# Two reads of one PSUM tile moved ahead in ACT's and DVE's order of work

**Profiler page.** The page is one execution under the profiler, slowest core; times in us unless marked ns, Lnnn a source line. Parts: engine busy times, 40 slices in busy tenths (PEclk is TensorE's granted clock), DMA queues, the critical chain, the costliest instruction groups (busy, mean ns, idle before and its releaser), DMA issues. The chain is left out here.

```text
span 476.6 us, 5646 instructions
## 1 busy us (share of the span) xinstructions
PE 424.9 (89%) x1854; PEld 344.8 (72%) x1854; DVE 387.0 (81%) x528; ACT 273.8 (57%) x327; POOL 250.1 (52%) x114
## 2 busy tenths in 40 slices
PE   7297759989999799998999799998999899999890
PEld 7175648867888688877888688877888688886760
DVE  6966995779868897788878797788977798788766
ACT  2355447644685449654684647664486547853461
POOL 2446543578246945469337764469346682455022
PEclk9589989997999889997999979997999979999996
DMA  7243315212262124412261213522162122521011
GB/s 258 79 142 96 102 62 175 88 49 85 89 222 72 62 88 136 165 52 88 83 206 63 88 53 121 179 88 74 58 218 90 57 75 88 178 88 46 0 44 44
DMA packets 21422, 48.23 MB, mean 101 GB/s; under 512 B 2080, under 2 KB 11040, under 8 KB 21280
## 3 DMA queue, kind: packets, MB, share of 16 engines
q1 hardware_dynamic: 21408, 48.05, 31.0%
HBM read 43.85 MB, written 4.19 MB: 101 GB/s over the span
## 5 line engine op out<-in xcount | busy, mean ns | idle before, releaser
L526 ACT CAST a_hi<-a_f 128x1024 fp32r<-128x1024 f32 x64 | 67.1, 1049 | 125.7 <-DVE a_f L696 125.7
L696 DVE TENSOR_TENSOR a_f<-a_f,adj_ring 128x1024 f32<-128x1024 f32 x64 | 118.9, 1858 | 24.2 <-ACT a_f L520 24.0
L701 DVE TENSOR_TENSOR a_lo<-a_f,a_hi 128x1024 fp32r<-128x1024 f32 x64 | 83.3, 1301 | 47.5 <-ACT a_hi L526 47.3
L1041 POOL TENSOR_TENSOR d_lo<-d_f,d_hi 128x1038 fp32r<-128x1038 f32 x24 | 66.0, 2752 | 89.1 <-ACT d_hi L545 89.1
L520 ACT ACTIVATE a_f<-ps_s 128x1024 f32<-128x1024 f32 x64 | 65.3, 1020 | 35.5 <-PE ps_s L301 35.5
L345 PE MATMUL ps_c<-d_hi,w_hi 128*128 128x512 f32 x184 | 76.6, 417 | 2.0 <-DVE w_lo L930 1.4
L345 PE MATMUL ps_c<-d_lo,w_hi 128*128 128x512 f32 x184 | 77.9, 423 | 0.0
L345 PE MATMUL ps_c<-d_hi,w_lo 128*128 128x512 f32 x184 | 76.9, 418 | 0.0
L1037 POOL TENSOR_TENSOR d_f<-h_f 128x1038 f32<-128x1038 f32 x24 | 66.5, 2770 | 10.4 <-ACT h_f L538 9.7
L1022 POOL TENSOR_TENSOR rstd<-rstd,neg_half 128x8 f32<-128x8 f32 (+1 forms) x9 | 19.5, 2172 | 56.7 <-DVE rstd L850 56.7
L314 PE MATMUL ps_n<-a_hi,msg_hi 128*128 128x512 f32 x128 | 42.8, 417 | 5.3 <-DVE a_lo L701 5.3
(11 more groups left out here) (200 smaller groups left out, 851.9 us busy)
## 6 DMA issues: line engine op xcount, KB each, us to landing
adj_ring<-adjT_in SPq DMA_DIRECT2D x64, 512.0 KB, 3.3
x_f<-xT_in SPq DMA_DIRECT2D x8, 512.0 KB, 4.1
x_gate<-xT_in SPq DMA_DIRECT2D x8, 512.0 KB, 4.9
out<-gates SPq DMA_DIRECT2D x16, 256.0 KB, 2.8
gates<-w_c_in SPq DMA_DIRECT2D x1, 1088.0 KB, 5.8
gates<-w_ih_in SPq DMA_DIRECT2D x2, 192.0 KB, 7.1
gates<-w_hh_in SPq DMA_DIRECT2D x1, 192.0 KB, 7.3
gates<-w_c_in SPq DMA_DIRECT2D x1, 64.0 KB, 2.9
```

The costliest lines, as they stand in the source:

```text
L526: act.copy(a_hi[c % 2][:], a_f[c % 2][:]).then_inc(a_hi_set, 1)
L696: dve.tensor_tensor(a_f[c % 2][:], a_f[c % 2][:], adj_ring[:, c % SLOTS, :], ALU.mult).then_inc(masked, 1)
L701: dve.tensor_tensor(a_lo[c % 2][:], a_f[c % 2][:], a_hi[c % 2][:].bitcast(F32), ALU.subtract).then_inc(a_lo_set, 1)
L1041: pool.tensor_tensor(d_lo[d][:], d_f[:], d_hi[d][:].bitcast(F32), ALU.subtract).then_inc(d_lo_set[d], 1)
```

**Old kernel.**

- time, median of 3 runs: 479.92 us (478.7 to 480.55)
- the profiled execution: time, span: 478.4 us, 476.6 us
- mean granted TensorE clock: 0.93
- busy TensorE (PE): 424.9 us, 89%
- busy VectorE (DVE): 387.0 us, 81%
- busy ScalarE (ACT): 273.8 us, 57%
- busy GpSimd (POOL): 250.1 us, 52%

**Computes.**

```python
h = relu(bn1(conv1d(x.T, conv1_w)))                # 1x1 convolution
h = bn2(conv1d(h, conv2_w, pad=8))                 # 17 taps
x_conv = relu(h + x.T).T
s = x @ w_se.T + b_se                              # 3 scores for each node
A = exp(-squared_distance(s, s)) * adj             # 1024 x 1024
x_nmp = A @ relu(x @ w_msg.T + b_msg)
gi = concat(x_conv, x_nmp) @ w_ih.T + b_ih
gh = x @ w_hh.T + b_hh
r = sigmoid(gi_r + gh_r); z = sigmoid(gi_z + gh_z)
n = tanh(gi_n + r * gh_n)
out = layernorm(x + (1 - z) * n + z * x)
```

**Change tried.** In the middle batches, `h_full` stands ahead of `a_high` (the rounded copy) of chunk 4 in ACT's order, as it did in batch 0; and `pre_n` stands ahead of `a_low` (the remainder) of chunk 3 in DVE's order, in batches 1 to 7. The waits of each function are unchanged.

```diff
                     if c == 0 and not first:
                         n_high(b - 1, True)
                         act_hn(b - 1)
-                    if c == 4 and first:
-                        h_full(b + 1, True, ps_m)
                     if c == 4 and not first:
                         act_n(b - 1)
+                    if c == 4 and not last:
+                        h_full(b + 1, True, ps_m)
                     if c == 6 and not last:
                         msg_high(b + 1, 1 - p, not first)
                     if c == 7 and not last:
...
                     if c == 3 and not first:
                         d_high(b, 0, True)
                         copy_m2(b)
-                    if c == 4 and not first and not last:
-                        h_full(b + 1, True, ps_m)
                     if c == 5 and not last:
                         d_high(b + 1, 2, True)
...
                     if c == 5 and not last:
                         messages_and_s(b + 1, True, not first)
+                    if c == 3 and not first:
+                        pre_n(b - 1)
                     a_low(b, c)
                     if c == 0 and not first:
                         c_even_low(b - 1)
                     if c == 3 and not first:
-                        pre_n(b - 1)
                         blend_x(b - 1)
```

**Estimate beforehand.** The prediction took TensorE's order-caused waits as removable, with DVE's load limiting the gain: likeliest 2.5 us in each of six middle batches, 15 us in all, giving 465 us, 8 times in 10 between 458 and 472.

**After the run.** The kernel now needs 2.5% more time.

The kernel became slower: 490.96 us (490.77 to 491.1, 4 runs) against 479.31 us (478.65 to 480.55, 4 runs), a ratio of 1.0246 with a 95% interval of 1.0226 to 1.0265. The profiled execution took 490.94 us, its span is 489.1 us.

What follows compares the result with a forecast made beforehand.

Steps and rivals of the forecast that it cites:

- TensorE's two waits: In a middle batch, 0.92 us for DVE's candidate sum and 1.53 us for ACT's activated copy; both from order, not work.
- idle time of ACT and of DVE: DVE's 1.22 us read fills its 1.18 us hole; ACT's 1.20 us write fits its 3.39 us wait for chunk 4's mask.
- would wait for DVE around chunk 6: TensorE, once ahead, waits for DVE around chunks 6 and 7, limiting the gain to 2 to 3.2 us a batch.
- So 14.7 us of TensorE idle time should go, and nothing is added.: Over the six middle batches TensorE's waits of 5.5 and 9.2 us vanish, and the moves cost nothing.
- gains the 1.18 us hole: DVE's idle time before chunk 3's remainder, 1.18 us, is gained by putting the candidate gate read into it.
- 2 to 3.2 us a batch by TensorE being ahead: Estimated gain of each middle batch, likeliest 2.5 us, so 6 x 2.5 = 15 us.
- The other side: DVE's order sets the period, GpSimd's earlier work lengthens masks, clock falls: batch grows 0.5 us, about 483 us; slower 0.03.
- The clock: TensorE's clock, 0.62 after the second wait but 1.00 in the first batch's same products, may give more; no time given.

**Why the prediction was wrong.**

The forecast was 465 us, the kernel took 490.96.

**The main cause.** The kernel is slower because ACT's early write lets GpSimd start its difference for the next batch, which reads what ACT wrote, right behind GpSimd's two additions. There it starts level with DVE's remainder of chunk 4, and the two do not run together: the remainder took 2.95 us in place of 1.22. DVE's order of work, with its waits for ACT, sets the batch's length, so a middle batch grew from 54.70 to 56.41 us. With ACT's write alone put ahead the kernel took 488.18 us, 9.0 us more than before, and a middle batch 56.39; with the whole change but GpSimd's difference held until that remainder was written it took 483.36 us, 7.6 us less than the 490.96 of the change, and a middle batch 54.92. With half of the difference left out the remainder took 2.09 us and a middle batch 55.65.

**What was right.** TensorE's two waits, 5.5 us for DVE's read and 9.2 for ACT's write over the six middle batches, did go. The moved write and read did fit into idle time of ACT and of DVE. That TensorE, once ahead, would wait for DVE around chunk 6 was also right: 18.9 us there in the middle batches after the change.

**Step that failed: "So 14.7 us of TensorE idle time should go, and nothing is added."** The prediction put the cost of the two moves at nothing. The wait of GpSimd for ACT's late write (1.15 us) had been the very place in which DVE's remainder ran undisturbed. The prediction called the early write free because ACT had idle time, and its main sum didn't follow what the write releases.

**Step that failed: DVE "gains the 1.18 us hole".** The prediction counted as gain the idle time ahead of chunk 3's remainder, into which the read of the candidate gate moved. It gains nothing. With that read alone put ahead, a middle batch took 54.70 us, as before, since DVE's blend with x that comes next grew from 2.03 to 3.47 us: at either start it ended 1.08 us after GpSimd's remainder of the convolution. The read of PSUM, which took 1.22 us while GpSimd worked, had been a good use of time in which the blend was held up. In the last batch the read even costs 2.3 us (46.25 in place of 43.91 with the read alone, 43.87 with ACT's write alone), because there it has to wait for TensorE, 1.81 us with the whole change, and chunk 3's remainder waits behind it.

**Step that failed: 2 to 3.2 us a batch by TensorE being ahead.** With GpSimd's difference held back and both of TensorE's waits gone, a middle batch still took 54.92 us; TensorE waited 3.3 us in it, for ACT and DVE, in place of the 2.45 before. Those waits were slack: they cost nothing while the work of DVE and ACT takes as long. The chain that ended last was DVE for 48% of the span, ACT for 20 and TensorE for 10 in that kernel; with the read alone put ahead, where ACT's late write remained, it was TensorE for 32% and DVE for 31, which speaks for two orders of about equal length there. The forecast had named DVE's load (45.75 of 54.70 us) and yet counted most of the 14.7 us.

**The other side.** The prediction did name GpSimd's earlier work lengthening DVE's as the way to a slower kernel, at 483 us with a chance of 0.03. The mechanism was right in kind, but was put on the masks (DVE's product of the exponential with the adjacency), where it is small (chunk 5's mask went from 1.75 to 2.40 us, while chunk 5's remainder went from 1.49 to 1.21), and not on the remainder. It was also priced at 0.5 us a batch in place of 1.71. The rows needed were at hand in the trace of before: GpSimd's additions ended at 271.18, DVE's remainder started at 271.19, and only the wait for ACT's write kept GpSimd from starting its 1.9 us difference there.

**The clock.** A higher clock was named as a possible extra. It came (0.94 to 0.97 over a middle batch) and did not shorten the kernel, as TensorE spent the gain in waiting.

The sum of DVE's rows over the middle batch read here closes: in chunk 3, +1.45 us for the blend, -1.18 and -0.20 for waits that went; in chunk 4, +1.73 for the remainder; in chunk 5, +0.65 for the mask, -0.46 for a wait and -0.28 for the remainder. Together +1.71, the growth of the period; in chunks 7 and 0 two waits changed against each other, by -1.10 and +1.14. Six such batches would be 10.3 us; the six together grew by 9.9 (from 329.84 to 339.76), as the sixth grew by only 1.1 (54.71 to 55.84). The last batch adds 2.4 (46.34 against 43.91) and the start 0.2: the 12.5 by which the span grew.

**What to carry to other kernels.**

Before moving a write ahead, ask which engine it releases and what then starts, and lay that beside DVE's timeline: an engine's pause may be what lets another run at full speed. Where DVE and GpSimd both work on SBUF, place DVE's reads of PSUM beside GpSimd's instructions and its two-SBUF-input instructions in GpSimd's pauses; filling a hole in DVE's order gains nothing if the next instruction then only waits for GpSimd. No run here tried such a placing to make the kernel faster. And a wait of the busiest engine is worth its time only if no other engine's order takes as long.

**What the runs showed of the hardware.**

A DVE instruction of 128x1024 float32 with two SBUF inputs takes 1.21 to 1.23 us alone. Started 0.03 to 0.15 us behind a GpSimd instruction of 1.91 to 2.54 us that reads SBUF, it ended 1.07 to 1.09 us after that one's end, at 2.95 to 3.48 us in all, and with the GpSimd instruction at 1.05 us it took 2.09 us. It is therefore held up for the other's whole length and not slowed in proportion. The Trainium skill ("SBUF — State Buffer", "SBUF: two separate sides") says that whichever of the two starts first keeps the shared port pair for the whole instruction and the other fully blocks; these numbers agree, and the one whose start the profile shows first, by as little as 0.03 us, was the one that ran undisturbed. The other order shows too: before the change the difference started level with DVE's blend with the candidate (272.33 both), the blend took 1.22 us, and the difference 2.99 in place of the 1.91 that it took when it came first; held back, it started 0.16 us behind that blend (328.18, 1.22 us) and took 2.84.
